# Reordering the end of an attention layer: earlier turns of the first tiles, and the last tile's norm on another engine

**Trace summary.** One profiled execution on the slowest core, in us unless ns is written; L12 is line 12 of the kernel. 1 busy time (PEld: TensorE's weight loads), 2 busy tenths in 40 slices (PEclk: granted clock), 3 DMA queues, 4 the chain that ended last, 5 costly groups with the idle time before them and its releaser, 6 DMA issues.

```text
span 131.4 us, 2918 instructions; the slowest of 8 cores (128.5 to 131.4 us)
## 1 busy us (share of the span) xinstructions
PE 117.9 (90%) x1044; PEld 93.2 (71%) x1045; DVE 104.2 (79%) x329; ACT 78.8 (60%) x153; POOL 50.9 (39%) x71
## 2 busy tenths in 40 slices
PE   5979989998979989979996999999999997999940
PEld 5967356435556579949996899999973444999940
DVE  0477989698798898863799869999989798799860
ACT  3047485984857587489915549910476589979400
POOL 2289557599999933510264200006620000000210
PEclk9999999999999999999999999999999999999996
DMA  3995999984899999992000000000000000000051
GB/s 98 192 205 74 102 164 141 128 123 80 160 167 97 202 184 120 180 222 41 7 5 0 0 0 0 5 0 5 2 0 0 0 0 0 5 0 7 0 141 29
DMA packets 24882, 9.48 MB, mean 72 GB/s; under 512 B 21408, under 2 KB 23584, under 8 KB 24864
## 3 DMA queue, kind: packets, MB, share of 16 engines
q1 hardware_dynamic: 23296, 6.95, 32.4%
q0 software_dynamic: 1152, 2.10, 11.7%
q10 hardware_dynamic: 416, 0.20, 0.5%
HBM read 5.57 MB, written 0.52 MB: 46 GB/s over the span
## 4 chain that ended last, share of the span: by engine, by line
PE 43%; DVE 23%; ACT 12%; POOL 9%; issue 6%; DMA 3%; DVEq 0%; POOLq 0%; ACTq 0%
DVE weighed_late L1765 4%; PE turned L1137 3%; ACT hn L1292 3%; DMA xs<-in_x 3%; PE scores L1137 3%; POOL rstd L742 2%; PE out_ps L1137 2%; DVE z L1765 2%; DVE z L1504 2%; POOL val_lo L840 2%; DVE stats L1555 2%; PE out_ps L672 2%; POOL src_lo L774 2%; ACT probs L1441 2%; PE spare L923 2%
## 5 line engine op out<-in xcount | busy, mean ns | idle before, releaser
L1292 ACT ACTIVATE hn<-xs,norm_bias,rstd 128x128 f32<-128x128 f32 x20 | 8.3, 484 | 17.1 <-POOL norm_bias L749 17.0
L742 POOL TENSOR_TENSOR rstd<-var_eps,minus_half 128x4 f32<-128x4 f32 (+2 forms) x12 | 9.8, 817 | 10.1 <-DVE minus_mean L1562 9.8
L848 PE MATMUL out_ps<-ident 128*128 128x128 f32 x76 | 11.6, 321 | 1.6 <-POOL ident L732 1.6
L774 POOL TENSOR_TENSOR src_lo<-probs,src_hi 128x1024 f16<-128x1024 f32 x6 | 12.8, 2132 | 0.5
L1441 ACT ACTIVATE probs<-z,exp_bias 128x1024 f32<-128x1024 f32 x8 | 9.2, 1151 | 5.7 <-DVE exp_bias L1494 4.0
L848 PEld LDWEIGHTS out_ps<-ident 128*128 128x128 f32 x76 | 11.1, 235 | 1.6 <-POOL ident L732 1.6
L827 POOL TENSOR_TENSOR xs<-xs,upd 128x256 f32<-128x256 f32 x2 | 1.5, 752 | 27.1 <-ACT upd L1413 27.1
L1355 ACT ACTIVATE src_lo<-scores 128x512 f32<-128x512 f32 x12 | 7.0, 596 | 4.8 <-DVE scores L1684 4.8
L1504 DVE CUSTOM_DVE_ANT_0 z<-scores,src_lo 128x512 f32<-128x512 f32 x12 | 8.2, 688 | 1.9 <-ACT src_lo L1355 1.7
L1431 ACT ACTIVATE squares<-code,minus_half 128x1024 bf16<-128x1024 f16 x8 | 9.2, 1156 | 0.6
L1684 DVE COPY_PREDICATED scores<-code,scores 128x512 f32<-128x512 int16 x12 | 8.3, 689 | 1.6 <-PE scores L674 1.3
(11 more groups left out here) (328 smaller groups left out, 369.2 us busy)
## 6 DMA issues: line engine op xcount, KB each, us to landing
code<-in_adj POOLq DMA_DIRECT2D x8, 256.0 KB, 8.3
xs<-in_x SPq DMA_DIRECT2D x2, 256.0 KB, 4.5
w_later<-in_later SPq DMA_DIRECT2D x1, 384.0 KB, 6.7
w_early<-in_early SPq DMA_DIRECT2D x1, 256.0 KB, 5.7
out_x<-xs SPq DMA_DIRECT2D x2, 128.0 KB, 2.1
w_early<-in_early SPq DMA_DIRECT2D x1, 195.5 KB, 5.9
codeT<-code SPq DMA_TRANSPOSE x8, 3.5
out_x<-xs ACTq DMA_DIRECT2D x1, 128.0 KB, 2.2
```

The costliest lines, as they stand in the source:

```text
L742: ins = nc.gpsimd.tensor_tensor(rstd[:, b:e], var_eps[:, b:e], minus_half[:, b:e], ALU.pow)
L774: nc.gpsimd.tensor_tensor(lo, probs[:, t % 2, :], hi, ALU.subtract).then_inc(crossed_lo, 1)
L848: nc.tensor.matmul(bank[:, 0:P], ident[:, :], ident[:, :], start=True, stop=True)
L1292: ins = nc.scalar.activation(hn[:, r, :], xs[:, r, :], ACT.Relu, scale=rstd[:, r:r + 1], bias=norm_bias[:, r:r + 1])
```

**Old kernel.**

- median of 3 runs: 132.6 us (131.59 to 132.88)
- the profiled execution's own time: 133.21 us
- its span, core by core: 128.5 to 131.4 us
- mean granted TensorE clock, core by core: 0.992 to 1.000
- TensorE matmuls busy: 117.9 us (90%)
- VectorE busy: 104.2 us (79%)
- ScalarE busy: 78.8 us (60%)
- GpSimd busy: 50.9 us (39%)

**Computes.**

```python
h = jnp.maximum(_layernorm(x, axis=-1), 0.0)
# layer 0: scores by edge type, leaky ReLU, softmax, weighted sum, projection
src, dst, val = h @ qw.T + qb, h @ kw.T + kb, h @ vw.T + vb
scores = jnp.einsum('bnd,det,bme->bnmt', src, a, dst)
s = jnp.take_along_axis(scores, jnp.clip(adj, 0)[..., None], axis=-1)[..., 0]
att = jax.nn.softmax(jax.nn.leaky_relu(s, 0.2), axis=-1)
x = x + (att @ val) @ pw.T + pb
h = jnp.maximum(_layernorm(x, axis=-1), 0.0)
# layer 1: mean over the neighbours
mask = (adj != 0).astype(h.dtype)
pooled = jnp.einsum('boi,bod->bid', mask, h) / counts
x = x + jax.nn.leaky_relu(h @ B + pooled @ W, 0.1)
# layers 2 and 3: two more kinds of attention, in the same frame
```

**Change tried.** The lists are those of the main pass, whose steps are numbered here by tile. TensorE turns tiles 0 and 1, and 2 and 3 of layer 1 (`t0`, `t1`) between the products of tiles 6 and 7 of layer 0, where it turned them after tile 7's. Their halves are taken ahead of tile 7's add, where they followed it and tile 7's statistics. The three dummy products go (each is two matmul records in the trace). Tile 7 is normed by VectorE, ahead of the low half of tiles 4 and 5, where ScalarE did it after evicting two projections. The turned tiles 0 and 1 go to another PSUM bank (`SCORES + 3` for `OUT`), since tile 6's product is in `OUT`. The pass over all edge types, which is not run with these inputs, changes too.

```diff
--- before.py
+++ after.py
@@ -64,7 +64,7 @@
 PAIRS = tuple((b, b + 2) for b in range(0, R, 2))
 CENTRED = ((1, 7, 8), (2, 6, 8), (3, 6, 8))
 DIRECT = ((2, 4, 6),)
-ON_DVE = ((2, 4, 6), (3, 6, 8))
+ON_DVE = ((1, 7, 8), (2, 4, 6), (3, 6, 8))
 EARLY_ROWS = 4
 ENDS_ON_ACT = ("val", "s_j")
 DVE_WH = 2
@@ -128,11 +128,12 @@
     t0, t1, t2, t3 = [("turn_h", 1, b, e, 0) for b, e in PAIRS]
     p0, p1, p2, p3 = [("proj", 1, b, b + 2, 0) for b in range(0, R, 2)]
     beside[(8, "D")] = [("stats", 1) + g0, ("rstd", 1) + g0]
-    beside[(9, "D")] = [("stats", 1) + g1, ("rstd", 1) + g1] + norm(1, *g0)
+    beside[(9, "D")] = [("stats", 1) + g1, ("rstd", 1) + g1] + norm(1, *g0) + [("fill",) + t0, ("fill",) + t1]
     last = [("stats", 1, 7, 8), ("rstd", 1, 7, 8)]
-    beside[(10, "D")] = [("fill",) + t0, ("fill",) + t1, ("warm", 3, (1,) + g0, TURNED + 1)]
+    beside[(10, "D")] = [("empty",) + t0, ("empty",) + t1]
     beside[(10, "D")] += [("add", 0, 7, 7)] + last if not all_types else []
-    beside[(10, "D")] += [("empty",) + t0, ("empty",) + t1, ("fill",) + p0] + norm(1, *g1)
+    beside[(10, "D")] += [("fill",) + p0] + norm(1, *g1)
+    beside[(10, "D")] += norm(1, 7, 8) if not all_types else []
     beside[(10, "D")] += [("fill",) + t2, ("fill",) + p1]
     beside[(10, "D")] = [("stats", 1, 6, 7), ("rstd", 1, 6, 7)] + beside[(10, "D")] + norm(1, 6, 7)
     order += tile_loop(LOOPS["0, all types"], 0, 0, beside) if all_types else first_loop(beside)
@@ -142,7 +143,8 @@
     seen = [("witness", r) for r in range(WITNESSED_IN_1)] if not all_types else []
     order += last if all_types else []
     order += [("empty",) + t2, ("empty",) + p0, ("fill",) + p2, ("empty",) + p1]
-    order += norm(1, 7, 8) + [("fill",) + t3, pool0[0], ("empty",) + p2, ("empty",) + t3, ("fill",) + p3, pool0[1]]
+    order += norm(1, 7, 8) if all_types else []
+    order += [("fill",) + t3, pool0[0], ("empty",) + p2, ("empty",) + t3, ("fill",) + p3, pool0[1]]
     order += seen[0:1] + [("empty",) + p3] + seen[1:4] + [pool1[0], pool1[1], pool0[2], pool1[2], pool0[3], pool1[3]]
 
 
@@ -633,7 +635,7 @@
                 return {
                     ("turn_h", 0): (SPARE, TURNED + 1)[b // 4], ("dst", 0): (SCORES + 3, SPARE)[b // 4],
                     ("src", 0): (OUT if k == 0 else SCORES + k % 2) if b == 0 else SPARE, ("val", 0): (SPARE, OUT)[b // 4],
-                    ("turn_h", 1): (OUT, TURNED, TURNED + 1, SPARE)[two],
+                    ("turn_h", 1): (SCORES + 3, TURNED, TURNED + 1, SPARE)[two],
                     ("proj", 1): (SCORES, SCORES + 1, SCORES + 2, TURNED)[two], ("pool", 1): SCORES + two,
                     ("turn_h", 2): (SPARE, SPARE, SCORES, SCORES + 1)[two],
                     ("s_j", 2): (TURNED + 1, TURNED + 1, TURNED, SPARE)[two],
```

**Outcome.** New time over old: 0.9951, so close to no change.

| | before | after |
|---|---|---|
| median of 20 runs each | 132.75 us | 131.8 us |
| after to before, 95% interval | | 0.9951 (0.9933 to 0.9969) |
| profiled execution, span by core | 128.5 to 131.4 us | 128.9 to 130.0 us |
| the same, mean of the eight cores | 129.8 us | 129.6 us |
| first mean of layer 1 to first neighbour count | 13.12 us | 12.01 us |

The kernel is 0.5% faster (0.31 to 0.67% by the interval; 0.49% of 132.75 us is 0.65 us). Some runs are slow as a whole (three of 137.8 to 139.6 us before, one of 133.4 us after); the medians hold them, the ratios and all means over runs leave them out. The last three lines are means over the eight cores of the profiled executions: the stage runs from the start of `minus_mean` of tiles 0 to 3 to the start of the first `degree`. It is 1.09 to 1.16 us shorter on every core.

A forecast was written before the change was run, and what follows sets the result against it. One chain over all engines from layer 0's last product to layer 1's pooling was taken to bound the stage; 1.2 us earlier less some 0.15 gave 1.05 us, from 132.6 to 131.55; predicted 131.5 us, range 130.7 to 132.6.

The forecast's parts named there:

- the sum: Layer 0's last product to layer 1's pooling: turn of tiles 6 and 7 1.2 us earlier, less some 0.15, gain 1.05 us.
- The 0.15 us: Last projection before layer 1's pooling: ScalarE's adjacency square holds back its eviction, costing some 0.15 us of the 1.2 us.
- The step that failed: Pooling and all behind it depend on the chain, so the kernel gains 1.05 us, from 132.6 to 131.55 us.
- the 1.2 us: Turn of tiles 6 and 7, ahead of layer 1's pooling: from about 57.8 against 59.04 us, 1.2 us earlier.
- The rival, a slower clock without the dummies: To the pooling, TensorE's clock falls to 1.2 GHz, doubling 3 to 4 us: about 134.8 us; slower by over 1%, 0.08.

**Why the prediction held, and where a step of it was wrong.**

**The stage gave what the sum said.** The prediction put the turns of tiles 0 to 3 (0.44 us) and their low halves ahead of tile 7's product and add, paid 0.5 us for that at the add, and expected the turn of tiles 6 and 7 1.2 us earlier, of which 0.15 would be lost behind it. The add came 0.45 us later, the turn 1.31 us earlier, and the first neighbour count 1.11 us earlier as a mean of the cores (13.12 to 12.01 us).

**The 0.15 us were lost at another place than the prediction said.** It had ScalarE's adjacency square hold back the eviction of the last projection. That eviction starts 0.42 us after the projection's low part before and after the change (60.70 to 61.12, 59.14 to 59.56). What grew is the time from the turn of tiles 6 and 7 to that projection's start, from 1.22 to 1.39 us: ScalarE takes their high half only behind the third projection's evictions. That the size fits is luck.

**The step that failed: that all behind the stage only moves with it.** Out of a gain of 1.05 us it was to leave 131.55 us; measured were 131.8 us, and a gain of about 0.65 us by the ratio of 0.9951. The way from the stage to the last add did keep its 63.97 us. But the end after the last store's issue grew from 2.74 to 3.69 us in the profiled runs. The cause is the program's code, not its work: ScalarE waits for its own code at the end. With tile 7's norm moved to VectorE, ScalarE's program is one instruction and its wait shorter, and a piece of code that had been fetched 7 us ahead of ScalarE's branch over the unused pass (an instruction packet of queue q14) is fetched only behind that branch. ScalarE goes on 3.03 us behind the branch as a mean, where it took 0.42 us, and each core ends 0.26 to 0.29 us after that.

The fetch has a second effect. It falls 0.5 to 0.7 us behind the last store's issue, ahead of most of its packets; nine of these start only when the code packet is done (1.7 to 2.8 us), and the store lands after 3.10 us instead of 2.37 as a mean of the cores. That alone would make up 0.73 of the 0.95 us. But the wait for code costs time without it too: with only the norm moved, one core (number 0) had its store landed after 1.9 us, as early as some cores before the change; ScalarE stood 1.96 us behind its branch, and the core ended 2.64 us after the issue, where those cores had ended after 2.1 to 2.3 us.

The same change with one idle copy put at the start of ScalarE's program had the early fetch back and the mean of the eight cores' spans 1.00 us shorter (129.04 against 130.04 us), with the same stage of 12.0 us. With the norm moved and nothing else changed, the stage was 0.41 us shorter, the early fetch missing, and the time the same (0.9994).

The Trainium skill, Runtime: NRT & Kernel Launch, section Instruction fetch mechanics, says that each engine's sequencer fetches its code in blocks over a DMA queue of its own, and that a taken branch out of the blocks it holds makes it wait for a fetch. Of the first the trace shows two queues with code packets, q8 and q14. With the second it agrees: behind the branch ScalarE stood 0.42 us where a q14 packet had come 7 us ahead of it, and 2.36 to 3.55 us where none had.

**Why so little of a loss of that size was seen.** The metric is the slowest of eight cores. Before the change the last store landed after 1.6 to 3.65 us, and one core or another had a late one already; after it all eight cores end 3.0 us or more after the issue. So where the mean of the eight cores lost the whole gain (130.02 us before, 130.04 after, on one chip), the slowest core kept 0.71 us of it (131.44 to 130.73). That the predicted 131.5 us and the measured 131.8 us lie so close is in part luck: the prediction knew neither the loss at the end nor that the metric hides much of it.

**Which part of the change did it.** The prediction gave the 1.2 us to the turns and to VectorE's norm together. The turns alone, with ScalarE's norm as before, had the stage at 11.91 us and took 0.9922 of the time before (0.9892 to 0.9953; the interval overlaps that of the whole change, 0.9933 to 0.9969, and the two were not timed side by side). The mean of the cores' spans fell from 129.23 to 128.19 us. Tile 7's factor was only one of two things that came late; the other was ScalarE's queue, and once the projections come earlier it is free for the norm in time. VectorE's norm instead holds the low half of tiles 4 and 5 back, a wait of 0.48 us at the third projection. So the move gained nothing in the stage, and it is the part that shortened ScalarE's program.

**The rival, a slower clock without the dummies, did not come.** The prediction saw a slower kernel, about 134.8 us, if the granted clock fell without the dummy products. (Its 3 to 4 us less the gain give 134.55 to 135.55 us.) With only the dummies taken out the granted clock was 0.997 to 1.000 on all cores, the stage 13.13 us and the ratio 1.0003. The granted clock stood at 1.00, the 2.4 GHz level, over the stage after the change. The dummies lay in a time in which the first projection had to wait for the high halves anyhow.

**What stays open.** Why the shorter program does without the fetch ahead of the branch was not found out, only that the length of ScalarE's program decides it: the packet is there on all cores of the five traces with 193 records of ScalarE, and missing on all cores of the three with 191. That q14 brings ScalarE's code is read from this and from ScalarE's waits. That the store's stragglers wait for the code packet is read from their times, to 0.01 us on all eight cores, and from their number; the trace does not name the DMA engine that carried each. And why the code packets near the end take anything from 0.3 to 2.5 us was not looked into.

**What to carry to other kernels.**

Compare two traces to the last instruction and on every core, not only in the stage that was changed: here the stage gave 1.1 us on all cores, and the end took 0.95 us of it back as a mean of the cores. When a change alters the number of an engine's instructions, look where the instruction packets fall, above all near the last branch and the last store, and how long each engine stands behind that branch; one idle instruction early in that engine's program is a cheap test. And when a change has several parts, time the main one alone: here the turns alone made the mean of the cores' spans 1.04 us shorter, and the whole change, on another chip, 0.02 us longer, since the norm's move only put the same wait elsewhere and brought the late fetch.

**What the hardware showed that was not expected.**

- One idle 128x1 copy on ScalarE at the start decided a code fetch 120 us later. With it an 8 KB packet comes 6.8 to 7.1 us ahead of ScalarE's last branch, which then costs 0.42 us. Without it the packet comes 0.14 to 0.46 us behind the branch, and ScalarE stands for 2.3 to 3.9 us. It was so on all eight cores, in two runs on two chips.
- A code packet can hold up a sixteenth of a store: on all eight cores after the change nine of the last store's packets start within 0.01 us of the code packet's end, up to 1.3 us behind the rest.
- The last 64 KB store takes 1.6 to 3.9 us from issue to landing, in one program and one execution: 1.6 and 3.9 us on neighbouring cores of the change with the idle copy.
